# Layer norm ahead of the edge tables, and accumulators cleared at other times

**Profiler page.** One profiled execution on the slowest core, in us unless ns is written; L12 is line 12 of the kernel. 1 busy time (PEld: TensorE's weight loads), 2 busy tenths in 40 slices (PEclk: granted clock), 3 DMA queues, 4 the chain that ended last, 5 costly groups with the idle time before them and its releaser, 6 DMA issues. The chain is left out here.

```text
span 2206.2 us, 36487 instructions
## 1 busy us (share of the span) xinstructions
PE 1826.0 (83%) x10647; PEld 1522.0 (69%) x10647; DVE 1588.9 (72%) x5193; ACT 1107.1 (50%) x2255; POOL 1227.4 (56%) x799
## 2 busy tenths in 40 slices
PE   2688997687878888888787278874999999999999
PEld 1356666466666666667676145761999999999999
DVE  4766666888777878773333087569888988889887
ACT  2544453122233232332222115226899999989987
POOL 1467787788777877887777700000344444444543
PEclk7599999798888999999999589665999999999999
DMA  9978877677788797989898792233687888888786
GB/s 316 353 133 169 165 122 124 113 125 127 125 157 160 129 197 120 178 157 205 174 180 143 102 305 75 68 105 97 191 236 233 238 230 239 239 231 238 228 230 155
DMA packets 324270, 392.32 MB, mean 178 GB/s; under 512 B 35621, under 2 KB 265976, under 8 KB 324062
## 3 DMA queue, kind: packets, MB, share of 16 engines
q1 hardware_dynamic: 193932, 253.82, 37.3%
q0 software_dynamic: 101664, 101.02, 33.7%
q10 hardware_dynamic: 28466, 35.04, 5.0%
HBM read 243.79 MB, written 146.95 MB: 177 GB/s over the span
## 5 line engine op out<-in xcount | busy, mean ns | idle before, releaser
L1145 POOL DMA_INDIRECT acc_dram<-third x566 | 898.6, 1588 | 275.3 <-issue 144.8
L2133 POOL DMA_INDIRECT out<-node,small x105 | 175.4, 1671 | 334.1 <-DVE node L2063 288.7
L565 PE MATMUL bank<-work,third 128*128 128x256 f32 x1132 | 307.3, 415 | 47.0 <-ACT third L1099 44.6
L1986 PE MATMUL bank<-up_parts 128*128 128x256 f32 (+1 forms) x2688 | 331.3, 283 | 3.5 <-DVE up_parts L2017 2.9
L1986 PEld LDWEIGHTS bank<-up_parts 128*128 128x128 f32 x2688 | 325.8, 193 | 5.1 <-DVE up_parts L2017 4.2
L1999 PE MATMUL bank<-down_parts 128*128 128x256 f32 x2520 | 315.6, 285 | 0.0
L1099 ACT ACTIVATE third<-bank 128x512 f32<-128x512 f32 x283 | 168.1, 597 | 277.6 <-DMA acc_dram<-third 211.4
L1999 PEld LDWEIGHTS bank<-down_parts 128*128 128x128 f32 x2520 | 305.5, 192 | 0.0
L565 PEld LDWEIGHTS bank<-work,third 128*128 128x128 f32 x1132 | 226.0, 212 | 87.9 <-ACT third L1099 50.4
L1089 ACT ACTIVATE third<-bank 128x512 f32<-128x512 f32 (+1 forms) x142 | 84.7, 597 | 345.0 <-PE bank L554 293.6
L2116 POOL DMA_INDIRECT node<-xh_dram,small x105 | 122.2, 1164 | 226.9 <-DVE small L1805 195.2
(11 more groups left out here) (290 smaller groups left out, 2959.9 us busy)
## 6 DMA issues: line engine op xcount, KB each, us to landing
turned<-in_w_up SPq DMA_DIRECT2D x56, 1024.0 KB
turned<-in_w_down SPq DMA_DIRECT2D x56, 1024.0 KB
work<-src_dram SPq DMA_DIRECT2D x141, 256.0 KB
acc_dram<-fixed SPq DMA_DIRECT2D x15, 1280.0 KB, 9.8
work<-xn_dram SPq DMA_DIRECT2D x146, 128.0 KB
work<-acc_dram SPq DMA_DIRECT2D x72, 256.0 KB, 4.5
at_dram<-turned ACTq DMA_DIRECT2D x48, 256.0 KB
work<-at_dram ACTq DMA_DIRECT2D x24, 512.0 KB
```

The lines of the kernel that those rows point to most:

```text
L565: k = e.matmul(bank[3 + h][:, (u - t) * D:(u - t + 1) * D], B[:, u % (2 * QUAD), :], win[:, q % 3, :], start=True, stop=True)
L1145: e.indirect_dma_start(acc_dram[i], bass.IndirectOffsetOnAxis(put_i[:, t:t + 1], 0), M[:, t % (ROW_QUADS * QUAD), :], None, compute_op=ALU ...
L1986: k = e.matmul(ps, W1s[:, 2 * b + wp, q, h * P:(h + 1) * P], xTs[:, 2 * b + xp, q, 0:w], start=(q == 0 and (wp, xp) == TERMS[0]), stop=(q ...
L2133: e.indirect_dma_start(out, bass.IndirectOffsetOnAxis(slot_i[:, n:n + 1], 0), yb[:, i % 2, c, :], None, bounds_check=N - 1, oob_is_err=Fal ...
```

**Starting point.**

| | before |
|---|---|
| time, median of 3 runs (lowest to highest) | 2211.94 us (2200.75 to 2214.32) |
| the profiled execution's own time, its span | 2206.2 us |
| busy share PE / DVE / ACT / POOL | 83% / 72% / 50% / 56% |
| the 566 indirect adds (line 1145) | 898.6 us busy on POOL, 1588 ns each, from 95.6 to 1258.2 us |
| idle on POOL before them | 275.3 us: 144.8 issue, 80.6 earlier adds, 40.4 ScalarE, 9.6 VectorE |
| layer norm, first VectorE instruction | 27.99 us |

**Computes.**

```python
xn = _layernorm(x, axis=-1)                      # x: 6250 x 256, float32
gathered = edge_weight[:, None] * xn[dst]        # 100000 edges
new_x = segment_sum(gathered, src, 6250)         # scatter-add by source node
out1 = tanh(batch_norm(new_x @ hamilton1)) @ hamilton2
x = x + out1 + mix(xn)                           # 8-head linear attention and a small MLP
x = x + ffn(layernorm(x))                        # mixture of 8 experts, top 2
```

**Modification.** The layer norm is cut into `norm_in` (statistics) and `norm_out` (scale and shift), and its first group stands ahead of the edge tables, the others between parts of them, on VectorE and TensorE alike. ScalarE issues the stores of row groups 0 and 1, GpSimd the loads of the mixer's weights. `EARLY` says from which edge tile on a second and a third accumulator are used. Fills 0 to 4 clear accumulator 1, 5 to 9 accumulator 2, and 10 to 14 accumulator 3.

```diff
-EARLY = (0, 16)
+EARLY = (8, 32)
...
+            # tensor_edges
+            turn_rows(0)
             (two products for the bases)
+            for c in range(1, G):
+                if c <= 3:
+                    columns(2 * c - 2)
+                    columns(2 * c - 1)
+                turn_rows(c)
...
+            # vector_edges
+            norm_in(0)
+            norm_out(0)
             e.wait_ge(s_edges, EDGES)
             e.tensor_copy(src_f, raw_src).then_inc(s_split, 1)
             e.tensor_copy(dst_f, raw_dst).then_inc(s_split, 1)
+            norm_in(1)
+            least_nodes()
+            norm_out(1)
+            norm_in(2)
+            bases()
+            columns(0)
+            columns(1)
+            norm_out(2)
...
+            norm_out(6)
...
+        def store_rows(e, c):
+            a, b = c * CT, (c + 1) * CT
+            e.dma_start(xn_dram[a * P:b * P, :].rearrange("(t p) d -> p t d", p=P), xn_ring[:, c % 2]).then_inc(s_xnd[c % 2], 16)
...
+            # scalar_edges
+                if c < 2:
+                    e.wait_ge(s_xn, b)
+                    store_rows(e, c)
...
+            # gpsimd_edges
+            e.wait_ge(s_edges, EDGES)
+            e.dma_start(Wkv, w_kv.rearrange("(k p) n -> p k n", p=P)).then_inc(s_w, 16)
+            (and the seven other loads of weights, until now in scalar_edges)
...
             # sync_edges
             e.wait_ge(s_set, SET_ZEROS)
-            for n in range(3):
-                fill(n)
+            fill(0)
...
-            for c in range(G):
-                a, b = c * CT, (c + 1) * CT
-                e.wait_ge(s_xn, b)
-                e.dma_start(xn_dram[a * P:b * P, :].rearrange("(t p) d -> p t d", p=P), xn_ring[:, c % 2]).then_inc(s_xnd[c % 2], 16)
-                fill(3 + c)
+            for c in range(2, G):
+                e.wait_ge(s_xn, (c + 1) * CT)
+                store_rows(e, c)
+                if c < 6:
+                    fill(c - 1)
             e.wait_ge(s_base, 2)
             ring_waits(e)
             e.wait_ge(s_tables, 1)
             for q in range(3):
                 window(q)
-            for n in range(3 + G, 5 * N_ACC):
+            for n in range(5, 10):
                 fill(n)
             for q in range(NQ - 3):
...
                 if q + 4 < NQ:
                     spread(q + 4)
                 window(q + 3)
+                if 1 <= q <= 5:
+                    fill(9 + q)
```

More of the change, by code:

```diff
@@ L254, in gps_layer @@
         vec = Steps(nc.vector, sem("vec"))
-        s_ve, s_root, s_rstd = sem("ve"), sem("root"), sem("rstd")
+        s_ve, s_root, s_rstd, s_warm = sem("ve"), sem("root"), sem("rstd"), sem("warm")
         s_xn, s_xnTp, s_xnT, s_xplus = sem("xn"), sem("xnTp"), sem("xnT"), sem("xplus")
@@ L525, in tensor_edges, with turn_rows, columns @@
         def tensor_edges(e):
[L526 to L532, removed]
+            def turn_rows(c):
+                for t in range(c * CT, (c + 1) * CT):
+                    e.wait_ge(s_xn, t + 1)
+                    if t >= 4:
+                        e.wait_ge(s_xnT, t - 3)
+                    for q in range(KC):
+                        k = e.transpose(bank[4 + t % 4][:, q * P:(q + 1) * P], xn_ring[:, t // CT % 2, t % CT, q * P:(q + 1) * P], ident)
+                    k.then_inc(s_xnTp, 1)
+            def columns(use):
                 rows = (src_f, raw_w, dst_f)[use // 2]
@@ L539, in tensor_edges @@
                 k.then_inc(s_colp, 1)
[L541 to L547, removed]
+            e.wait_ge(s_masks, 1)
+            turn_rows(0)
+            e.wait_ge(s_diag, 2)
+            e.matmul(bank[2][:, 0:2 * P], ones[:, :], diag.rearrange("p a b -> p (a b)"), start=True, stop=True).then_inc(s_diagp, 1)
+            e.wait_ge(s_diag, 4)
+            e.matmul(bank[3][:, 0:2 * P], ones[:, :], diag_t.rearrange("p a b -> p (a b)"), start=True, stop=True).then_inc(s_diagp, 1)
+            e.wait_ge(s_split, 2)
+            for c in range(1, G):
[3 more added lines that the diff above has]
+                turn_rows(c)
             def between(q):
@@ L819, in vector_edges @@
             e.memset(b2row, 0.0).then_inc(s_set, 1)
[L821 to L840, removed]
@@ L842, in vector_edges, with norm_in, norm_out @@
-            for use in range(6):
+            def norm_in(c):
+                a, b = c * CT, (c + 1) * CT
+                e.wait_ge(s_x[c], x_landed(c))
+                for t in range(a, b):
+                    vec.done(e.bn_stats(stats[:, t, :], X[:, t, :]))
+                vec.wait()
+                for t in range(a, b):
+                    k = e.bn_aggr(mv[:, t, :], stats[:, t, :])
+                k.then_inc(s_ve, 1)
+            def norm_out(c):
+                a, b = c * CT, (c + 1) * CT
+                e.wait_ge(s_root, c + 1)
+                vec.done(e.reciprocal(rstd[:, a:b], ve[:, a:b]))
+                e.wait_ge(s_ve, c + 1)
+                vec.wait()
+                e.scalar_tensor_tensor(out=shift[:, a:b], in0=mv[:, a:b, 0], scalar=-1.0, in1=rstd[:, a:b],
+                                       op0=ALU.mult, op1=ALU.mult).then_inc(s_rstd, 1)
@@ new lines, in least_nodes @@
+            def least_nodes():
+                vec.done(e.tensor_reduce(least, raw_dstq, AX.X, ALU.min))
+                vec.wait()
+                vec.done(e.tensor_scalar(least, least, float(NP_ - P), None, ALU.min))
+                vec.wait()
+                e.wait_ge(s_masks, 7)
+                for h in range(2):
+                    e.tensor_scalar(diag[:, h, :], ident, least[:, h:h + 1], None, ALU.mult).then_inc(s_diag, 1)
+                vec.done(e.tensor_reduce(least_t, raw_dst[:, 0:2, :], AX.X, ALU.min))
+                vec.wait()
+                for h in range(2):
+                    e.tensor_scalar(diag_t[:, h, :], ident, least_t[:, h:h + 1], None, ALU.mult).then_inc(s_diag, 1)
@@ L843, in vector_edges, with bases, columns @@
+            def bases():
+                e.wait_ge(s_diagp, 1)
+                e.tensor_copy(base_row, bank[2][:, 0:2 * P]).then_inc(s_base, 1)
+                e.tensor_copy(base_i, bank[2][:, 0:2 * P]).then_inc(s_base, 1)
+                e.wait_ge(s_diagp, 2)
+                e.tensor_copy(base_t, bank[3][:, 0:2 * P]).then_inc(s_base, 1)
+            def columns(use):
                 col = (src_c, w_c, dst_c)[use // 2]
@@ L846, in vector_edges @@
                 e.tensor_copy(col[:, g0 * P:g1 * P], bank[use % 2][:, 0:(g1 - g0) * P]).then_inc(s_cols, 1)
+            norm_in(0)
+            norm_out(0)
+            e.wait_ge(s_edges, EDGES)
+            e.tensor_copy(src_f, raw_src).then_inc(s_split, 1)
+            e.tensor_copy(dst_f, raw_dst).then_inc(s_split, 1)
+            norm_in(1)
[6 more added lines that the diff above has]
+            norm_out(2)
+            norm_in(3)
+            columns(2)
+            columns(3)
+            norm_out(3)
+            norm_in(4)
+            columns(4)
+            columns(5)
+            norm_out(4)
+            norm_in(5)
             e.wait_ge(s_cols, 6)
@@ L856, in vector_edges @@
             vec.done(e.tensor_scalar(far, dst_rel, float(P), None, ALU.is_ge))
+            norm_out(5)
+            norm_in(6)
             vec.wait()
@@ L1032, in last_edges, with norm_root @@
                         dram[E - E_TAIL:E].rearrange("(t j) -> t j", t=1)).then_inc(s_edges, 16)
+        def store_rows(e, c):
+            a, b = c * CT, (c + 1) * CT
+            e.dma_start(xn_dram[a * P:b * P, :].rearrange("(t p) d -> p t d", p=P), xn_ring[:, c % 2]).then_inc(s_xnd[c % 2], 16)
         def scalar_edges(e):
+            def norm_root(c):
+                a, b = c * CT, (c + 1) * CT
+                e.wait_ge(s_ve, c + 1)
+                e.activation(ve[:, a:b], mv[:, a:b, 1], ACT.Sqrt, bias=eps_col).then_inc(s_root, 1)
             edge_rows(e, raw_src, src)
@@ L1041, in scalar_edges @@
                         dst[q_full * QE:E].rearrange("(q j) -> q j", q=1)).then_inc(s_edges, 16)
+            e.wait_ge(s_set, SET_EPS)
+            e.activation(ve[:, 0:1], eps_col, ACT.Sqrt).then_inc(s_warm, 1)
+            e.wait_ge(s_warm, 1)
+            norm_root(0)
             e.wait_ge(s_split, 1)
             e.dma_start(src_dram.rearrange("(g t) j -> t g j", t=P), src_f).then_inc(s_srcd, 16)
[L1044 to L1057, removed]
             def turned_row(t):
@@ L1062, in turned_row @@
                              ACT.Copy).then_inc(s_xnT, 1)
-            e.wait_ge(s_set, SET_EPS)
-            norm_root(0)
             for c in range(G):
@@ L1130, in gpsimd_edges @@
             e.iota(iota_n, [[1, HI * WIDEST]], base=0, channel_multiplier=0, allow_small_or_imprecise_dtypes=True).then_inc(s_masks, 1)
+            e.wait_ge(s_edges, EDGES)
+            e.dma_start(Wkv, w_kv.rearrange("(k p) n -> p k n", p=P)).then_inc(s_w, 16)
+            e.dma_start(WqT, w_qt.rearrange("(k p) n -> p k n", p=P)).then_inc(s_w, 16)
```

(7 more changed lines are left out.)

**Forecast.** It took DMA engines (98% busy, 347 GB/s) to bound the kernel up to the first edge work, then GpSimd's adds, each waiting for the one before. Terms -21 + 20 + 6 = +5 us gave 2217 us, range 2196 to 2240.

**Effect.** Change in run time: +1.2%.

| | before | after |
|---|---|---|
| time, median (lowest to highest) | 2210.53 us (2200.75 to 2214.32, 4 runs) | 2235.51 us (2216.52 to 2239.74, 4 runs) |
| ratio, 95% interval | | 1.0117, 1.0074 to 1.0160 |
| the profiled execution: its time; its span | 2206.2 us (span) | 2237.38 us; span 2235.8 us |
| busy share PE / DVE / ACT / POOL | 83 / 72 / 50 / 56% | 82 / 71 / 50 / 55% |
| first row window; first add (add 0) | 89.66; 95.62 us | 80.17; 85.88 us |

The kernel became slower by 25 us, 1.2%. Four marks in the table, read down, say where (the adds are numbered from 0): the first add comes 9.7 us earlier, add 8 comes 16.0 us later, add 32 comes 21.4 us later, the last add 26.7 us later, and the span ends 29.6 us later. The loss is made between add 0 and add 32 and is then carried to the end.

A forecast was written before the change was run, and what follows sets the result against it.

The forecast's parts named there:

- the first term of the sum: Before the first row window: five fills moved behind it (18.9 us) and an earlier layer norm (2 us) bring add 0 about 21 us earlier.
- The first eight adds: Adds 0 to 7 on GpSimd, sharing one accumulator with seven fills following closely: about 49 us instead of 29.0, 20 us lost.
- The next 24 adds: Adds 8 to 31 on GpSimd, sharing two accumulators: about 2.5 us each, 60 us instead of 54.1, 6 us lost.
- The strongest way to slower: Fills spread over the first quads hold all eight single adds at 9.6 us: 76 us, 47 more; about 2244 us.
- the likeliest case: Whole kernel: earlier start against slower early adds, +5 us in sum, 2217 us; within 1% given 0.70.

**Why the prediction was right about the sharing and wrong about the start.**

**The cause of the outcome.** GpSimd adds the rows of one edge tile after the other into accumulators in DRAM; these adds are numbered from 0 here. The kernel lost 25 us (ratio 1.0117, 1.0074 to 1.0160), and the rows put the loss among its first adds, which share accumulators: eight adds in a row go into one accumulator, and the next 24 into two, and each must wait for the add before it to land. That one line (`EARLY = (8, 32)` in place of `(0, 16)`), changed alone in the kernel before, is enough for a loss of this size (2231.34 us against 2204.29 us, ratio 1.0096, 1.0057 to 1.0136), and it put add 32 at 200.32 us, where the whole change has it at 200.14 us and the kernel before at 178.72 us. Beside the sharing, all else in the change moved add 32 by 0.2 us. That does not make all else free: with the sharing put back as it was, the moved fills cost time of their own (see "What stays open"), so the two losses do not add up.

**Where the expected gain went.** The step that failed is the first term of the sum: that five fills of zeros moved behind the first row window, at 347 GB/s 18.9 us, and an earlier layer norm, 2 us, bring this window and with it the first add 21 us earlier. (A row window is the load of 128 rows of the normed x for the edge work; the first one waits until all rows are stored.) The first add came 9.7 us earlier. The stretch ahead of the first window did wait for DMA bytes, with ten fills in it: with the new norm order alone and all fills left where they were, the window did not come earlier at all (91.82 us, before 89.66) and the time stayed (ratio 1.0008, 0.9970 to 1.0046). But that bound ends after some 7 us. With the fills moved and the old norm order the window came to 82.49 us, with both to 80.17 us, and with no fill at all ahead of it still only to 77.70 us, while the DMA engines stood at a 34% share. What bounds it then is the layer norm: 49 activations on ScalarE, one for each row tile, which write into a ring of two buffers and wait until a buffer's old rows are stored. In the changed kernel they run from 21.6 to 73.7 us with 14.6 us of waits. In the old order, with the fills moved, they start at 33.8 us and end at 75.2 us with 4.0 us of waits. An earlier start that runs into waits of its own buys 1.5 us at the end of the chain. A busy share of 98% said what bound the stretch, but not how close behind it the next bound lay; that could have been read before the change from the norm's 49 activations, which took 48 us and themselves waited for only 10.9 us of that.

**The first eight adds.** Forecast were 49 us from add 0 to add 8, 20 us more than before, as two and a half intervals of 9.6 us beside fills and five and a half of 4.6 us without; measured were 54.7 us, 25.8 us more. The mechanism was right, the number of long intervals was not: five of the eight are 6.8 to 10.0 us long. Sharing alone makes it 45.6 us (95.79 to 141.39), 16.6 us more, with two long intervals. The other 9.1 us come with fills of the third accumulator, which SyncE issues during these adds:

```profile
109.26 0.44 SPq L1212 DMA_DIRECT2D acc_dram<-fixed  x1
...
115.67 0.63 SPq L1212 DMA_DIRECT2D acc_dram<-fixed  x1
...
128.49 0.44 SPq L1212 DMA_DIRECT2D acc_dram<-fixed  x1
```

One of them falls into each of the intervals from add 2 to 3, 3 to 4 and 6 to 7, and these are 6.8, 7.5 and 7.8 us long, where the kernel with sharing alone has 4.3, 4.6 and 4.1. These 9.1 us undo the 9.7 us by which the first add is earlier, which is why fills and norm together moved add 32 by next to nothing.

**The next 24 adds.** Forecast were 60 us, 2.5 us for each add into two accumulators in turn, 6 us more than before; measured were 59.5 us (140.61 to 200.14), 5.4 us more.

**The sum.** Forecast -21 + 20 + 6 = +5 us; measured at add 32, -9.7 + 25.8 + 5.4 = +21.4 us. Most of the difference is the first term. The last add is 26.7 us later: the loss stays, and 5.3 us more come in from there to the last add, over 534 adds. No run here explains them, and with the norm order alone, where the time stayed, this stretch is 4.1 us longer too. The range, 2196 to 2240 us, held 2235.51 us by its width: the likeliest time, 2217 us, was 18.5 us off, and the outcome, slower by over 1%, was the one given a chance of 0.18. The strongest way to slower (all eight single adds at 9.6 us, 2244 us) was nearer to the time than the likeliest case: the eight adds took 54.7 us and not 76, but the earlier start was worth less than half of what both took it for.

**The round trip of an add.** Without fills beside it, one accumulator takes an add every 4.1 to 4.8 us; GpSimd is busy for 1.55 us of that and could start one every 1.86 us, so one accumulator alone holds it to less than half of its pace, two to somewhat below it (24 adds in 59.5 us, 2.5 us each), and only three nearly keep it going (16 adds in 31.5 us before the change, 2.0 us each). The Trainium skill, DMA: Bandwidth & Descriptors, section Anatomy of one DMA — SWDGE (gpsimd) path, puts a fixed part of about 2.0 us on each DMA, mostly the wait until the write is confirmed, and the rest at bytes over 436 GB/s; an estimate from that page for the 128 KB of one tile is 2.3 us. The trace agrees roughly: an interval of 4.1 to 4.8 us less the 1.55 us on GpSimd leaves 2.5 to 3.3 us; beside fills the interval was up to 10.2 us, and there the measurement decides.

**What stays open.** With the accumulators put back and the moved fills and norm order kept, the time was 2226.06 us (ratio 1.0058, 1.0011 to 1.0105). With the fills put back as well it was 2205.86 us (ratio 1.0008, 0.9970 to 1.0046). So with the old sharing the place of the fills alone is worth some 20 us between medians, and putting back the one line that suffices for the loss does not bring the time before back. Where these 20 us go is not shown. Add 1 waits there until 103.75 us for the second accumulator's fills, but the last add comes at 1263.90 us with the fills moved and at 1263.57 us with them back, and the two traces are of executions of 2217.45 and 2214.57 us; none of the runs of 2224 us and more has a trace.

**What to carry to other kernels.**

Before work is moved off a stretch that looks full, look for the chain that runs just under it: the gain ends where that chain takes over, here after 7 of 19 us. And where each DMA into a target must wait for the one before it, that wait limits the throughput from the first one on: price such a chain as its round trip (4.5 us here) against the issuing engine's pace (1.86 us), and do not start it with fewer targets than it takes to cover that ratio, even for a few steps: here the 21.4 us lost by add 32 were not made up by the last add, 534 adds later.

**What was not expected of the hardware.**

The layer norm that stands ahead of the edge tables starts its activations 12.2 us earlier than the old order with the same fills, and ends 1.5 us earlier. Most of what it loses on the way goes to operations of VectorE that are held beside GpSimd. VectorE after, 25 to 63 us: a pair of 128x128 products takes 0.48 us, the next pair 3.99 us, and a small operation on 128x7 that takes 0.17 us elsewhere 3.69 us:

```profile
25.91 0.48 DVE L855 TENSOR_SCALAR work<-fixed,work 128x128 f32<-128x128 f32 x2
26.30 0.41 DVE L856 TENSOR_REDUCE work<-third 128x2 f32<-128x256 int32 x1
26.75 3.99 DVE L859 TENSOR_SCALAR work<-fixed,work 128x128 f32<-128x128 f32 x2
...
59.28 3.69 DVE L845 SCALAR_TENSOR_TENSOR small<-small 128x7 f32<-128x7 f32 x1
```

GpSimd's additions of `xn` to X at the same times:

```profile
26.50 3.96 POOL L1179 TENSOR_TENSOR node<-node,work 128x1792 f32<-128x1792 f32 x1 [6.65 <-ACT work L1107]
...
58.98 3.96 POOL L1179 TENSOR_TENSOR node<-node,work 128x1792 f32<-128x1792 f32 x1 [1.53 <-ACT work L1107]
```

Both of VectorE's long rows begin 0.25 to 0.30 us after one of GpSimd's and end with it (30.7 and 30.5 us; 62.97 and 62.94 us); together they are 7.0 us longer than their like. Not every operation is held: seven statistics of the norm take 2.38 us beside GpSimd's addition from 37.39 us and 2.38 us with none beside them. ScalarE's two waits for VectorE, 4.47 and 3.82 us in the changed kernel, are the ones that follow them; the old order waits only 0.5 us for VectorE in its activations. The Trainium skill, SBUF — State Buffer, section SBUF: two separate sides, says that VectorE and GpSimd share one pair of ports under an exclusive lock, and that VectorE operations of certain modes, or with two SBUF inputs against a GpSimd one that reads SBUF, block for the whole instruction when they start second; by that rule the row at 59.28 us, which has two inputs in SBUF, has to wait, and the trace agrees; the pair at 26.75 us fits it if these products ran in such a mode, which the trace does not show. No run here took the additions away from there, so what the norm order would bring without them is not shown.
